# Graph network on one core: a bias by an accumulating transfer, a new order of roots, norms and copies, and a third slot of gathered sums

## The edit

In the perceptron stage, the bias of the last product is no longer a product of its own: GpSimd adds it to `x` with an accumulating transfer, once the second norm has read the chunk, and VectorE waits for that transfer before it adds the product. Copy 3 of the relation products goes from VectorE to ScalarE and copy 6 from ScalarE to VectorE. On ScalarE the root of the third norm now comes after the second norm and copy 3, and the first norm comes before the first relu. TensorE interleaves the relation products differently. In the first node stage the sums get a third slot, lent by the table's rows; bias, squares and sums of a chunk follow its join at once; and the second loop spans two turns less.

```diff
 # nodes_a_stage
+        idle_rows = table.rows[...][:, 0:JB * A.WS].rearrange("p (j w) -> p j w", j=JB)
-        nodes = AttentionNodes(A, sb, node_a, ...)
+        nodes = AttentionNodes(A, sb, node_a, ..., [idle_rows])     # depth 3
 # scalar
-                if inside(i):
-                    nodes.s_exp(e, i)
-                    turn_attr(i)
                 if inside(i - 1):
                     ...
                     e.activation(square[:, k % 2, :, :], chunk(agg, k), ACT.Square)
+                if inside(i):
+                    nodes.s_exp(e, i)
+                    turn_attr(i)
 # gpsimd
-                if k >= 2:
-                    e.wait_ge(*turn_a.at(k - 1))
+                if k >= 3:
+                    e.wait_ge(*turn_a.at(k - 2))
                 nodes.p_fetch(e, k)
 # vector, first loop: before turn_attr(i-1), bias(i-2), v_join(i-1), v_logit(i)
+                    nodes.v_join(e, k, step)          # k = i - 1
+                    ...                               # bias of k
+                    turn_attr(k)
                 if inside(i):
                     nodes.v_logit(e, i, step)
 # vector, second loop: before v_rows(i-4), v_turn(i-3), v_scale(i-2), v_stats(i-1), residual(i)
+            for i in range(NK + 2):
+                v_turn(i - 2); v_scale(i - 1); residual(i); v_rows(i - 2); v_stats(i)
 # tensor, first loop: the column sums of k-1 now stand before the transposes of k

 # nodes_b_stage
-        by_vector = (3,)
+        by_vector = (6,)
 # gpsimd
-            for k in range(NK):
+            for k in range(2):
                 nodes.p_fetch(e, k)
+            for i in range(NK + 1):
+                if inside(i - 1):
+                    k = i - 1
+                    e.wait_ge(*norm2.normed.at(k + 1))
+                    e.dma_start(chunk(x, k), io["c_b3"].unsqueeze(1).broadcast_to([P, JB, D]), accum_op=ALU.add
+                                ).then_inc(x_biased[k % 2].sem, 16)
+                if inside(i + 2):
+                    nodes.p_fetch(e, i + 2)
 # scalar
                     relation(i - 3, 0)
                     relation(i - 3, 1)
-                    relation(i - 3, 2)
                 if inside(i - 1):
                     norm2.s_root(e, i - 1)
-                if inside(i - 2):
-                    norm3.s_root(e, i - 2)
+                if inside(i - 3):
+                    relation(i - 3, 2)
                 ...
                     norm2.s_norm(e, k, hn2[:, k % 2, :, :], chunk(x, k), ACT.Relu)
-                    relation(i - 3, 4)
+                    relation(i - 3, 3)
                 if inside(i - 2):
+                    norm3.s_root(e, k)
                     norm3.s_norm(e, k, hn3[:, :, :], chunk(x, k), ACT.Relu)
                 if inside(i - 1):
                     turn(i - 1, h2_transposed, h2_turned_s, hT2[:, (i - 1) % 2, :], 3)
+                if inside(i - 3):
+                    relation(i - 3, 4)
                 ...
                     relation(i - 3, 5)
-                    relation(i - 3, 6)
                 if inside(i):
                     norm1.s_root(e, i)
+                    norm1.s_norm(e, i, y, y, ACT.Identity)
                 if inside(i - 1):
                     relu(i - 1, product_1, hidden_1, mid1, 2, b12[:, 2:3])
-                if inside(i):
-                    norm1.s_norm(e, i, y, y, ACT.Identity)
 # vector
             def add_product(k):
                 e.wait_ge(*product_3.at(k + 1))
+                e.wait_ge(*x_biased[k % 2].at(16 * (k // 2 + 1)))
                 ...
                     add_product(i - 2)
+                if inside(i - 1):
+                    norm2.v_scale(e, i - 1, step)
+                if inside(i - 2):
                     norm3.v_stats(e, i - 2, chunk(x, i - 2), step)
-                if inside(i - 1):
-                    norm2.v_scale(e, i - 1, step)
-                if inside(i - 3):
-                    relation(i - 3, 3)
                 if inside(i - 2):
                     norm3.v_scale(e, i - 2, step)
                 if inside(i):
                     nodes.v_join(e, i, step)
                 ...
                     norm1.v_scale(e, i, step)
+                if inside(i - 3):
+                    relation(i - 3, 6)
 # tensor
-                        e.matmul(ps[:, 2 + h, 0:n * P]..., ones[0:1, :], bc(par[0:1, 2, :]...), start=True, stop=False)
                         for m in range(n):
-                            done = e.matmul(ps[...], mid2[...], w3[:, :], start=False, stop=m == n - 1)
+                            done = e.matmul(ps[...], mid2[...], w3[:, :], start=True, stop=True)
 # tensor, relations: before 2,3,4,5 | turn h2 | 6 | turn h3 | product 1 | 0 | product 2 | 1
 # tensor, relations: after  2,3 | turn h2 | 4,5 | turn h3 | product 1 | 6 | 0 | product 2 | 1
```

More of the change, by code:

```diff
@@ L1376, in build, with __init__ @@
     class NodeSums:
-        def __init__(self, name, sb, sums, W, depth=2):
+        def __init__(self, name, sb, sums, W, depth=2, lent=()):
             self.sums, self.depth = sums, depth
-            self.buf = sb(name, [P, depth, JB, W])
+            own = sb(name, [P, depth - len(lent), JB, W])
+            self.slots = [own[:, i, :, :] for i in range(depth - len(lent))] + list(lent)
             self.fetched = [sem_of(f"{name}_fetched{i}", 16 * JB * turns(NK, depth, i)) for i in range(depth)]
@@ L1386, in p_fetch, with of @@
                 j = k * JB + b
-                e.indirect_dma_start(out=self.buf[:, k % self.depth, b, :], out_offset=None, in_=self.sums,
+                e.indirect_dma_start(out=self.of(k)[:, b, :], out_offset=None, in_=self.sums,
                                      in_offset=bass.IndirectOffsetOnAxis(ap=sum_row[:, j:j + 1], axis=0)
                                      ).then_inc(self.fetched[k % self.depth].sem, 16)
+        def of(self, k):
+            return self.slots[k % self.depth]
         def wait(self, e, k):
@@ L1394, in build, with __init__ @@
     class AttentionNodes:
-        def __init__(self, L, sb, node_l, out_of, near=None):
+        def __init__(self, L, sb, node_l, out_of, near=None, lent=()):
             H = L.H
@@ L1400, in __init__ @@
             self.L, self.node_l, self.out_of = L, node_l, out_of
-            self.sums = NodeSums("node_sums", sb, L.sums, L.WS)
+            self.sums = NodeSums("node_sums", sb, L.sums, L.WS, 2 + len(lent), lent)
             self.own = sb("own_rows", [P, 2, JB, L.W])
@@ L1412, in p_fetch @@
         def p_fetch(self, e, k):
-            if k >= 2:
-                e.wait_ge(*self.joined.at(k - 1))
+            if k >= self.sums.depth:
+                e.wait_ge(*self.joined.at(k - self.sums.depth + 1))
             self.sums.p_fetch(e, k)
@@ L1429, in v_logit @@
             H, bj = L.H, [P, JB, L.H]
-            zz, R, m = self.z[:, s, :, :], self.sums.buf[:, s, :, :], self.mx[:, s, :, :]
+            zz, R, m = self.z[:, s, :, :], self.sums.of(k), self.mx[:, s, :, :]
             rm = R[:, :, L.M0:L.M0 + H]
@@ L1463, in heads @@
                 return ap[:, :, 0:L.NW].rearrange("p j (h c) -> p j h c", h=H)
-            a, b, den = heads(self.sums.buf[:, s, :, :]), heads(self.own[:, s, :, :]), self.den[:, s, :, :]
+            a, b, den = heads(self.sums.of(k)), heads(self.own[:, s, :, :]), self.den[:, s, :, :]
             of_sums, of_own = self.ex[:, s, 0, :, :], self.ex[:, s, 1, :, :]
@@ L1505, in nodes_a_stage @@
                           io["b_att_dst"].rearrange("h c -> (h c)").unsqueeze(0))
+        bias_b = sb("bias_b", [P, D])
+        table = Table(B, sb, weights, node_b, sb("bias_ext", [P, B.W]))
+        idle_rows = table.rows[:, :, :, :].rearrange("p s j w -> p (s j w)")[:, 0:JB * A.WS].rearrange("p (j w) -> p j w", j=JB)
         nodes = AttentionNodes(A, sb, node_a, lambda k: chunk(agg, k),
                                (ps[:, 7, :], ps[:, 5:7, :].rearrange("p b v -> p (b v)")[:, 0:JB * D].rearrange(
-                                   "p (j h c) -> p j h c", j=JB, h=A.H)))
-        bias_b = sb("bias_b", [P, D])
-        table = Table(B, sb, weights, node_b, sb("bias_ext", [P, B.W]))
+                                   "p (j h c) -> p j h c", j=JB, h=A.H)), [idle_rows])
         square, attr_T = table.hn, table.hT
@@ L1621, in vector @@
             then(e.tensor_copy(by_head[:, :, 0:B.C], bias_b[:, :].rearrange("p (h c) -> p h c", h=B.H)))
-            for i in range(NK + 2):
+            for i in range(NK + 1):
                 if inside(i - 1):
-                    turn_attr(i - 1)
-                if inside(i - 2):
-                    k = i - 2
+                    k = i - 1
+                    nodes.v_join(e, k, step)
                     e.wait_ge(*nodes.joined.at(k + 1))
@@ L1633, in vector @@
                         first_mean()
-                if inside(i - 1):
-                    nodes.v_join(e, i - 1, step)
+                    turn_attr(k)
                 if inside(i):
@@ L1662, in residual @@
```

(53 more changed lines are left out.)

## The computation

```python
# layer 0, nodes: join edge sums with the node's own row, then a norm over all nodes
out = segment_sum(alpha[:, None] * h[src], dst, N) + bias
mean = jnp.mean(out, axis=0); var = jnp.mean((out - mean) ** 2, axis=0)
x = x + relu((out - mean) * rsqrt(var + EPS) * gamma + beta)
# layer 1, nodes
y = out.reshape(n, H * C) + bias + h
x = x + relu(layernorm(y) * ln_gamma + ln_beta)
# layer 2, a perceptron on [h, sum of edge_attr, u]
h = relu(model_in @ W1 + b1); h = relu(h @ W2 + b2)
x = x + (h @ W3 + b3)
# layer 3, products with 8 relation matrices
h = einsum('nd,rdo->rno', relu(layernorm(x)), W_rel)
```

## The kernel as it stood

| what | before |
|---|---|
| times of three executions | 9691.57, 9695.7, 9668.18 us |
| profiled execution, its own time and its span | 9708.31 us, 9702.5 us |
| first node stage, gathers until the second loop begins | about 2604 to 2782 us |
| first node stage, second loop | about 2782 to 2932 us |
| perceptron stage | about 6150 to 6530 us |
| one of its turns, from one relation copy (6361.64) to that of the next turn (6385.80) | 24.16 us |
| busy from 6350 to 6400 us: PE, ACT, DVE, POOL | 46.93, 41.73, 42.39, 13.22 us of 50 |
| DMA share and rate there | 0.62, 229 GB/s |

### Profiler output for the unedited kernel

The page is one execution under the profiler, slowest core; times in us unless marked ns, Lnnn a source line. Parts: engine busy times, 40 slices in busy tenths (PEclk is TensorE's granted clock), DMA queues, the critical chain, the costliest instruction groups (busy, mean ns, idle before and its releaser), DMA issues.

```text
span 9702.5 us, 57509 instructions
## 1 busy us (share of the span) xinstructions
PE 649.1 (7%) x2460; PEld 433.2 (4%) x2460; DVE 3381.5 (35%) x6204; ACT 1028.9 (11%) x3093; POOL 4958.0 (51%) x5237
## 2 busy tenths in 40 slices
PE   1100000000140000000000000580000000000000
PEld 1100000000140000000000000340000000000000
DVE  6545555555563222222222222761111111111113
ACT  1222222222120000000000000460000000000000
POOL 5666666666457444444444444226444444444445
PEclk6555555555565555555555555795555555555555
DMA  4456566566432222222222222452121122212122
GB/s 156 146 167 202 188 197 197 183 197 202 161 111 90 67 73 69 68 73 69 73 70 72 70 73 67 168 196 71 64 67 67 65 69 68 68 66 69 67 68 97
DMA packets 344911, 1045.34 MB, mean 108 GB/s; under 512 B 111529, under 2 KB 139564, under 8 KB 306594
## 3 DMA queue, kind: packets, MB, share of 16 engines
q1 hardware_dynamic: 157746, 670.54, 19.2%
q0 software_dynamic: 172192, 365.19, 13.8%
q10 hardware_dynamic: 14544, 5.93, 0.2%
HBM read 527.27 MB, written 513.96 MB: 107 GB/s over the span
## 4 chain that ended last, share of the span: by engine, by line
SPq 35%; issue 31%; DVE 14%; another core or an unknown queue 9%; PE 3%; ACTq 3%; ACT 3%; POOL 2%; DMA 1%; DVEq 0%; POOLq 0%
SPq L250 20%; SPq L249 7%; SPq L247 7%; DVE ps L1281 2%; DVE ps L1256 2%; ACTq L250 2%; POOL node_sums L1387 2%; DVE edge_rows L1286 1%; ACT edge_rows L1220 1%; DVE edge_rows L1264 1%; PE ps L2028 1%; DVE edge_logit L1356 1%; DVE fine L592 1%; ACT hn L1761 1%
## 5 line engine op out<-in xcount | busy, mean ns | idle before, releaser
L2113 POOL DMA_INDIRECT edge_rows<-table_rel,rel_row x1523 | 1436.8, 943 | 1654.7 <-DMA sums_rel<-edge_rows 1110.1
L1158 POOL DMA_INDIRECT edge_rows<-table_b,src_i x1523 | 1437.1, 944 | 1650.7 <-DMA sums_b<-edge_rows 1168.9
L1158 POOL DMA_INDIRECT edge_rows<-table_a,src_i x1568 | 1481.1, 945 | 702.9 <-issue 478.3
L2197 DVE TENSOR_TENSOR edge_rows<-edge_rows,ps 128x1024 f32<-128x1024 f32 x195 | 237.9, 1220 | 2290.1 <-DMA edge_rows<-table_rel 2209.8
L1286 DVE TENSOR_TENSOR edge_rows<-edge_rows,ps 128x1032 f32<-128x1032 f32 (+1 forms) x390 | 484.2, 1241 | 966.8 <-remote 804.0
L1350 DVE TENSOR_TENSOR edge_rows<-edge_rows,ps 128x2112 f32<-128x2112 f32 (+1 forms) x99 | 230.9, 2332 | 1009.5 <-ACT ps L1223 975.3
L1220 ACT ACTIVATE edge_rows<-edge_rows,weight_decay 128x129 f32<-128x129 f32 x1560 | 494.0, 391 | 212.9 <-issue 212.7
L1281 DVE TENSOR_TENSOR ps<-edge_rows,ps 128x1032 f32<-128x1032 f32 (+1 forms) x390 | 485.6, 1245 | 8.6 <-issue 1.9
L1316 DVE TENSOR_TENSOR z<-edge_rows,dst_logit 128x16 f32<-128x16 f32 (+2 forms) x198 | 39.7, 201 | 1191.7 <-DMA edge_rows<-table_b 1176.4
L1223 ACT ACTIVATE ps<-weight_decay 128x128 f32<-128x128 f32 (+1 forms) x99 | 27.7, 280 | 3041.2 <-DVE weight_decay L1337 1567.2
L2144 ACT ACTIVATE ps<-keep 128x16 f32<-128x16 f32 x98 | 19.6, 201 | 2995.2 <-issue 1559.2
(11 more groups left out here) (296 smaller groups left out, 3215.3 us busy)
## 6 DMA issues: line engine op xcount, KB each, us to landing
sums_a<-edge_rows SPq DMA_DIRECT2D x98, 2064.0 KB
sums_b<-edge_rows SPq DMA_DIRECT2D x98, 1120.0 KB, 4.2
edge_rows<-in_ea SPq DMA_DIRECT2D x98, 1024.0 KB
sums_rel<-edge_rows SPq DMA_DIRECT2D x98, 1024.0 KB, 3.9
table_rel<-rel SPq DMA_DIRECT2D x98, 512.0 KB
edge_rows<-table_b SPq DMA_DIRECT2D x2880, 0.5 KB
edge_rows<-table_b ACTq DMA_DIRECT2D x2880, 0.5 KB
edge_rows<-table_rel ACTq DMA_DIRECT2D x2880, 0.5 KB
```

Of the source, the lines that this page charges most:

```text
L1158: e.indirect_dma_start(out=rows[:, s, i, 0:L.W], out_offset=None, in_=L.table, in_offset=bass.IndirectOffsetOnAxis(ap=src[:, at:at + 1], a ...
L2113: e.indirect_dma_start(out=rows[:, s, i, :], out_offset=None, in_=table_rel, in_offset=bass.IndirectOffsetOnAxis(ap=rel_row[:, at:at + 1], ...
```

## Timing with the edit

About level: a run takes 0.28% more time than it did.

The kernel became slower: 9704.0 us (27 runs) against 9679.4 us (27 runs), ratio 1.0028 with an interval of 1.0022 to 1.0034. By the ratio that is 27 us more (the medians lie 24.6 us apart), where some 3 us less had been forecast.

| stretch of the trace | before | after |
|---|---|---|
| first node stage, from the first gather of sums to the last scatter | 2604.5 to 2947.6: 343.1 us | 2596.3 to 2915.6: 319.3 us |
| perceptron stage, from the first gather of its sums to the first gather of relation rows | 6127.1 to 6528.7: 401.6 us | 6084.8 to 6530.9: 446.1 us |
| one perceptron turn, mean distance of ScalarE's second relu over 8 and 5 turns | 24.4 us | 30.0 us |

The account below looks back on a forecast made before the run. TensorE looked like the perceptron turn's bound, but the turn also closes through ScalarE and VectorE; VectorE's own work bounds the first node stage's second loop. 9691.6 + 23 - 25 gave about 9689 us; predicted 9688, range 9640 to 9730 us.

Parts of the forecast that it names:

- the sum: Whole kernel: 9691.6 us plus 23 for the perceptron stage, less 25 for the first node stage, about 9689 us.
- it has most of a turn to land: Perceptron stage: the accumulating transfer of the bias has most of a turn to land; no cost was put in.
- The late third root: Perceptron stage, ScalarE: third root 4.8 us later, VectorE's scaling and the join wait; 2.4 us a turn net, stage about +23.
- the second credit: Perceptron stage, ScalarE: the first norm no longer waits for the first relu, which gives back 1.2 us a turn.
- The bias products beside the path: Perceptron stage, TensorE: the missing bias product, about 2 us a turn, lies beside the closing path; nothing given back.
- The first node stage: First node stage: a third slot lets gathers run one chunk further ahead, gaining some 25 of GpSimd's 28.9 us idle.
- the second loop: First node stage: the second loop is bound by VectorE's own work and stays within a few us.
- these waits could not be bridged: Slower case: first node stage gains only 5 us, perceptron turn grows 3 us, about 9724 us; over 0.3% slower: 0.24.

## Looking back

### Why the prediction was wrong

The kernel was forecast to stay where it was (3 us less) and became 27 us slower. The range around the forecast was wide enough for the time, but the sum had put the term that decided, the transfer of the bias, at nothing.

**The main cause: the transfer of the bias.** Put into the old kernel by itself it made it slower by 0.53% (9744.2 us), and the perceptron turn grew from 24.4 to 30.5 us, as long as with the whole change (30.0 us). GpSimd issues it in place of two bias products on TensorE, and it reads one row of 512 bytes for each of 128 partitions x 7 nodes, 896 pieces a turn. While these pieces move, for 10 to 12 us of each turn, the core moves some 40 GB/s instead of up to 400, and the stores of the relation rows stand still (none of their packets in the 6 us looked at); their buffers come free late, and ScalarE, which must copy the next products into them, waits up to 4.8 us in the changed kernel, up to 8.3 us with the transfer alone. TensorE idles behind it, and its granted clock falls with that: 0.98 from 6250 to 6350 us before, 0.87 in the changed kernel, 0.90 with the transfer alone, 0.97 with the bias in long pieces (below). How much of the loss is the wait and how much the slower products after it, no run separates.

With the bias laid out so that each partition reads 3,584 bytes in one piece, all else of the change kept, the kernel took 9673.9 us, 0.12% less than the kernel before instead of 0.28% more. That is 0.40%, or 39 us, for the same bytes and the same addition. Without the addition and with the short pieces it stayed slow (ratio 1.0031).

**The step that failed.** The prediction had looked only at whether the transfer lands in time: "it has most of a turn to land". It did land nearly in time: 17.7 us after its issue with the transfer alone, where VectorE waited for it 3.4 us over nine turns, and not at all in the changed kernel. But the transfer was priced at nothing because its result is not needed soon; what it would hold up on the way, seven stores of 512 KB a turn on the same 16 DMA engines, was not asked, although the profile before showed these engines busy at a share of 0.62. In place of nothing, the short pieces cost 39 us with the new order and, in the old order, 0.58% or 56 us (1.0053 with short against 0.9995 with long pieces). The whole by the ratios: 29 us gained in the first node stage, 17 us lost by the rest of the perceptron stage, 39 us by the short pieces, 27 us in all.

The Trainium skill, in "DMA: Bandwidth & Descriptors", section "Queues, rings and completion order", says that a DMA engine goes round its queues a packet at a time, typically 9 to 17 descriptors and at most 64. This case's trace doesn't bear that out as it stands: it records the transfer as packets of one 512-byte piece each (461 of them, 0.24 MB, in 6 us), and the queue of the stores had none in between. The two would agree if an engine's whole share, 56 of the 896 pieces, counted as one packet for the round, which no row shows. Why the stores' queue stands still stays open; that it does is what the trace shows.

**The late third root: the wait was right, the sum around it was not.** The prediction said that the root of the third norm, now behind the second norm and two copies, holds VectorE and costs 2.4 us a turn net: 4.8 us later, less 1.2 us for a copy that leaves VectorE and 1.2 us for the first norm ahead of the first relu; 23 us for the stage. Moved by itself in the old kernel the root cost 0.34%, 33 us, and VectorE waited 2.8 us at a time for it; the whole new order, with the bias products kept, cost 0.36%, 35 us, with a turn of 27.2 us, so 2.8 us more. The part of the sum that was wrong is the second credit: with the relu back in front of the norm the turn fell from 27.2 to 26.4 us. With the norm in front, ScalarE runs the first relu, waits 1.9 us for the product that needs it, and runs the second relu; the norm used to fill that gap.

**The two costs don't add.** By the ratios the new order alone costs 35 us, the transfer alone 51 us, and both together about 56 us (the change less what its first node stage gains); by the length of the perceptron stage in the traces 31.3, 52.1 and 44.5 us. With the short pieces the new order made the stage no longer (446.1 us against 453.7 in the old order); with the long pieces it cost 20.6 us (409.7 against 389.1). The reading is that where the stores set the turn, the late root hides behind them.

**The bias products beside the path: true of the old order, not of the new.** The prediction gave nothing back for them. Taking them off TensorE, with the transfer in long pieces in their place and the old order, moved the kernel by 0.05% (interval from 0.16% faster to 0.05% slower) and the turn by 0.6 of the 2 us that they take. The chain of waits of the kernel before had named them with 9%, but without them TensorE waited for the copies of its relation products instead, 17.7 us (12.5 for VectorE's, 5.2 for ScalarE's) over eight turns against 6.2 us before: 1.4 of the 2 us a turn went there. The change has the new order, though, and there the same exchange took the turn from 27.2 to 25.9 us and the stage from 432.9 to 409.7 us. So with the long pieces all that the change does in the perceptron stage cost 8 us by the traces and 17 us by the ratios (0.9988 against 0.9970), where the sum had 23 us: it had the cost of the order too low, and the gain from the products that went as well.

**The first node stage: the right size, in part by luck.** Forecast were 25 us of gain, all for the third slot; alone the changed stage gave 0.30%, 29 us, and the trace has it 23.8 us shorter. The third slot lets the gathers run on while VectorE waits for a releaser that the trace doesn't name, but the gathers end only 14.7 us earlier; the other 9 us come behind them, 5.7 of them in the second loop, which was forecast to stay within a few us. No run has the third slot without the new order of that stage. That these waits could not be bridged, the way in which the prediction let the time end higher, did not come true; the time ended higher by the transfer.

### What to carry to other kernels

Work that leaves a compute engine for a transfer is not free just because its result is not needed soon: ask what else is in the DMA queues in that stretch, what waits for that, and how many pieces the new transfer is cut into. The broadcast of a short row was here cheap in bytes and dear in pieces (448 KB in 896 pieces); laid out once in the length that a partition takes, no engine was seen to wait for it or for a store behind it. A part that a run in the old order shows to be beside the path can lie on it in the new one, as the bias products did. In a pipelined loop in which every engine's order is fixed, write down for each moved instruction who stands behind it on the engine that waits for it; and test one moved line in the old order, not one line moved back in the new one, where the other lines have come to rely on it.

### What the runs showed of the hardware

The plain copy of 512 bytes broadcast to 128 x 7 places moved 2.9 GB/s per busy DMA engine; the accumulating one moved 0.24 MB for 33.2% of 16 x 6 us, 7.5 GB/s per busy engine, and yet let no other transfer through. The trace cuts the two differently: the copy into packets of some 4 KB (96 for 0.38 MB), the accumulating transfer into packets of 512 bytes (461 for 0.24 MB). The gathers of this stage, in rows of 560 bytes from different addresses, moved 3.87 MB for 6.1% of 16 x 200 us, 19.8 GB/s per busy engine, in the kernel before:
```profile
DMA packets 13154, 44.33 MB, mean 222 GB/s; under 512 B 2144, under 2 KB 2144, under 8 KB 13141
...
q0 software_dynamic: 1728, 3.87, 6.1%
```
So pieces of about that length are not slow in every transfer. What sets the bias apart is that all its pieces read the same 512 bytes, and that it is a direct transfer and not a gather. A run with a direct transfer of 512-byte pieces from different addresses would tell which, and was not made; the long pieces, too, repeat one row, but 128 times instead of 896. This stays open.

An accumulating transfer from device memory into the core's own memory costs little in long pieces: 448 KB a turn without a wait on any engine that would show.

TensorE, busy at a granted clock of 1.00 until then, idled 4.0 us for the second norm in the run with the new order and the two roots back to back, and its next stretches (start to end, length, busy times of PE, PEld, DVE, ACT, POOL, then the clock) were:
```profile
6365.00:6368.00 3.00, 3.00 (x9) 1.34 (x8) 2.73 (x11) 0.70 (x2) 0.00 (x0) 1.00 0.57 231
6369.00:6372.00 3.00, 0.00 (x0) 0.00 (x0) 2.86 (x9) 3.00 (x7) 0.00 (x0) 0.97 0.42 175
...
6374.00:6377.00 3.00, 3.00 (x6) 1.45 (x5) 2.55 (x7) 2.48 (x7) 2.39 (x3) 0.50 0.64 221
...
6380.00:6384.00 4.00, 4.00 (x16) 2.31 (x15) 1.06 (x3) 2.74 (x7) 1.89 (x2) 1.00 0.96 271
```
0.50 is the lower of its two levels, 1.2 GHz. With the new order and the bias by products, but the root left behind the norm, it idled 2.2 us at the same place and kept 1.00. The eight relation products that took 3.6 us there took 5.8 us behind the longer gap. In the changed kernel the fall came without a single gap of 4 us: in the turn shown above TensorE idled 2.1 us for a copy that stood behind a store, was busy for 2.0 us, idled 3.2 us for the second norm, and ran its next eight relation products in 5.2 us.
